# Second attention: scores as one plain fp32 product, and three kinds of copies on ScalarE

## The edit

The scores become one plain fp32 product of `queries` and `key_heads`; the high and low parts, and the subtractions that made the low ones, are gone, and GpSimd writes one masked copy of the keys for each unit. ScalarE normalises the tokens (a scale of `rstd` and a bias `recentre`, which is -mean times rstd), copies the context rows and copies the values out of PSUM; VectorE did these. The value bias isn't added to the values: setup multiplies it with `w_out` on TensorE and adds it to the output bias.

```diff
@@ -1780,22 +1780,18 @@
...
-    queries = sb("queries", [P, MT])
-    queries_hi = [sb(f"queries_hi{j}", [P, GU, 2, S], F32R) for j in range(2)]
-    queries_lo = [sb(f"queries_lo{j}", [P, GU, 2, S], F32R) for j in range(2)]
-    keys = sb("keys", [P, MT])
-    keys_hi = [sb(f"keys_hi{j}", [P, GU, S], F32R) for j in range(2)]
-    keys_lo = [sb(f"keys_lo{j}", [P, GU, S]) for j in range(2)]
+    queries = [sb(f"queries{j}", [P, GU, 2, S]) for j in range(2)]
+    keys = [sb(f"keys{j}", [P, GU, S]) for j in range(2)]
     values = [sb(f"values{j}", [P, GU, 4, VW]) for j in range(2)]
-    key_heads_hi = [sb(f"key_heads_hi{i}", [P, HH, S], F32R) for i in range(2)]
-    key_heads_lo = [sb(f"key_heads_lo{i}", [P, HH, S], F32R) for i in range(2)]
+    key_heads = [sb(f"key_heads{i}", [P, HH, S]) for i in range(2)]
     negmax = [sb(f"negmax{i}", [P, HH]) for i in range(2)]
...
@@ -1830,8 +1828,7 @@
         @block.gpsimd
         def _(pool):
             for j in range(2):
-                nc.gpsimd.memset(queries_hi[j][:].bitcast(F32), 0.0)
-                nc.gpsimd.memset(queries_lo[j][:].bitcast(F32), 0.0)
+                nc.gpsimd.memset(queries[j][:], 0.0)
                 nc.gpsimd.memset(heads[j][:], 0.0)
                 nc.gpsimd.memset(values[j][:], 0.0).then_inc(cleared, 1)
             pool.wait_ge(cleared, 2)
@@ -1843,21 +1840,31 @@
         def _(act):
             factors_scalar(act)
 
+        @block.tensor
+        def _(pe):
+            pe.wait_ge(wide_ready, 2)
+            nc.tensor.matmul(p_bias, b_value_wide[:], w_out[:], start=True, stop=True).then_inc(bias_made, 1)
+
         @block.vector
         def _(vec):
             factors_vector(vec)
+            nc.vector.scalar_tensor_tensor(recentre[:], mean, -1.0, rstd, ALU.mult, ALU.mult)
             nc.vector.tensor_tensor(fold[:], ident[:, 0:S], ident[:, S:P], ALU.add).then_inc(step_ready, 1)
             vec.wait_ge(step_ready, 1)
             nc.vector.tensor_reduce(head_mask[:], fold[:].rearrange("p (j d) -> p j d", d=DH1), AX.X, ALU.add)
             vec.wait_ge(weights_in, 16 * len(loads))
-            nc.vector.tensor_scalar(w_out[:], w_out[:], gates[:, 1:2], None, ALU.mult)
-            nc.vector.tensor_scalar(b_out[:], b_out[:], gates[:, 1:2], None, ALU.mult)
+            nc.vector.tensor_scalar(w_out[:], w_out[:], gates[:, 1:2], None, ALU.mult).then_inc(wide_ready, 1)
+            nc.vector.tensor_copy(b_value_wide[:], b_value[:].broadcast_to([P, P])).then_inc(wide_ready, 1)
+            nc.vector.tensor_scalar(b_out[:], b_out[:], gates[:, 1:2], None, ALU.mult).then_inc(step_ready, 1)
+            vec.wait_ge(step_ready, 2)
+            vec.wait_ge(bias_made, 1)
+            nc.vector.tensor_tensor(b_out[:], p_bias, b_out[:], ALU.add)
 
 
...
@@ -1885,15 +1892,13 @@
             for u in range(GU):
                 if exists(g, NM):
                     k = GU * g + u
-                    pe.wait_ge(key_heads_ready, 2 * (k + 1))
+                    pe.wait_ge(key_heads_ready, k + 1)
                     if u == 0:
-                        pe.wait_ge(queries_lo_ready, 2 * (g + 1))
+                        pe.wait_ge(queries_ready, 2 * (g + 1))
                     if exists(g - 1, NM) or u >= 2:
                         pe.wait_ge(shifted_ready, k - 1)
-                    o, q_hi, k_hi = p_scores[u % 2][:], queries_hi[j][:, u, :, :], key_heads_hi[u % 2][:]
-                    nc.tensor.matmul(o, q_hi, k_hi, start=True, stop=False)
-                    nc.tensor.matmul(o, q_hi, key_heads_lo[u % 2][:], start=False, stop=False)
-                    nc.tensor.matmul(o, queries_lo[j][:, u, :, :], k_hi, start=False, stop=True).then_inc(scores_made, 1)
+                    nc.tensor.matmul(p_scores[u % 2][:], queries[j][:, u, :, :], key_heads[u % 2][:],
+                                     start=True, stop=True).then_inc(scores_made, 1)
                 gt, ut = unit_before(g, u, 2)
                 if exists(gt, NM):
                     k = GU * gt + ut
...
@@ -1997,25 +2002,39 @@
                         act.wait_ge(values_made, 2 * (g + 1))
                     nc.scalar.copy(ctxT[:], p_turn[:].rearrange("p (b s) -> p b s", s=S).unsqueeze(2)
                                    .broadcast_to([P, GU, 2, S])).then_inc(ctxT_ready, 1)
+                if u == 1 and exists(g + 2, NM):
+                    for t in range(TT):
+                        tile = bass.ds(TT * (g + 2) + t, 1)
+                        nc.scalar.activation(normed[:, t, :], x_sb[:, tile, :], ACT.Identity, scale=rstd[:, tile], bias=recentre[:, tile])
+                    nc.scalar.copy(ctx_rows[:], ctx_sb[:, bass.ds(TT * (g + 2), TT), :]).then_inc(normed_ready, 1)
                 if u == 2 and nxt:
                     act.wait_ge(queries_made, g + 2)
                     if exists(g - 1, NM):
                         act.wait_ge(scores_made, GU * g)
-                    if exists(g, NM):
-                        act.wait_ge(queries_lo_ready, 2 * (g + 1))
-                    nc.scalar.activation(queries[:], p_turn[:], ACT.Identity, bias=b_query[:]).then_inc(queries_hi_ready, 1)
                     for half in range(2):
                         rows = slice(half * S, half * S + S)
-                        nc.scalar.activation(queries_hi[1 - j][rows, :, half, :], p_turn[rows, :], ACT.Identity,
-                                             bias=b_query[rows, :]).then_inc(queries_hi_ready, 1)
+                        nc.scalar.activation(queries[1 - j][rows, :, half, :], p_turn[rows, :], ACT.Identity,
+                                             bias=b_query[rows, :]).then_inc(queries_ready, 1)
                 if u == 3 and nxt:
                     act.wait_ge(keys_made, g + 2)
                     if exists(g - 1, NM):
-                        act.wait_ge(key_heads_ready, 2 * GU * g)
-                    if exists(g, NM):
-                        act.wait_ge(keys_lo_ready, g + 1)
-                    nc.scalar.activation(keys[:], p_turn[:], ACT.Identity, bias=b_key[:]).then_inc(keys_hi_ready, 1)
-                    nc.scalar.activation(keys_hi[1 - j][:], p_turn[:], ACT.Identity, bias=b_key[:]).then_inc(keys_hi_ready, 1)
+                        act.wait_ge(key_heads_ready, GU * g)
+                    nc.scalar.activation(keys[1 - j][:], p_turn[:], ACT.Identity, bias=b_key[:]).then_inc(keys_ready, 1)
+                if u in (4, 6) and nxt:
+
+                    n = 2 * (g + 1) + (u - 4) // 2
+                    act.wait_ge(values_made, n + 1)
+                    if exists(g - 1, NM):
+                        act.wait_ge(heads_made, GU * g)
+                    for jj in range(2):
+                        rows = slice(jj * S, jj * S + S)
+                        for half in range(2):
+                            cut = slice(half * S, half * S + S)
+                            src = p_values[rows, :, cut].rearrange("p b (i jj d) -> p b i jj d", i=4, jj=2)[:, :, :, jj, :]
+                            at = half * 2 * DH1 + jj * DH1
+                            last = nc.scalar.copy(values[1 - j][rows, 2 * (u - 4):2 * (u - 4) + 4, :, at:at + DH1], src)
+                            if half:
+                                last.then_inc(values_ready, 1)
 
         over_groups(act, steps)
 
@@ -2035,14 +2054,11 @@
                 if exists(gk, NM):
                     k = GU * gk + uk
                     if uk == 0:
-                        pool.wait_ge(keys_lo_ready, gk + 1)
+                        pool.wait_ge(keys_ready, gk + 1)
                     if exists(gk - 1, NM) or uk >= 2:
                         pool.wait_ge(scores_made, k - 1)
-                    for heads_of, part in ((key_heads_hi[uk % 2], keys_hi[jk][:, uk, :].bitcast(F32)),
-                                           (key_heads_lo[uk % 2], keys_lo[jk][:, uk, :])):
-                        nc.gpsimd.tensor_tensor(heads_of[:], part.unsqueeze(1).broadcast_to([P, HH, S]),
-                                                head_mask[:].unsqueeze(2).broadcast_to([P, HH, S]),
-                                                ALU.mult).then_inc(key_heads_ready, 1)
+                    nc.gpsimd.tensor_tensor(key_heads[uk % 2][:], keys[jk][:, uk, :].unsqueeze(1).broadcast_to([P, HH, S]),
+                                            head_mask[:].unsqueeze(2).broadcast_to([P, HH, S]), ALU.mult).then_inc(key_heads_ready, 1)
 
         over_groups(pool, steps)
 
@@ -2079,55 +2095,12 @@
                             p_heads[rows, :, half * w:half * w + w].rearrange("p i (jj d) -> p i jj d", jj=2),
                             rsums[uv % 2][rows, :, :].unsqueeze(3).broadcast_to([S, 4, 2, DH1]),
                             ALU.mult).then_inc(heads_ready, 1)
-                if u == 3 and nxt:
-
-                    vec.wait_ge(queries_hi_ready, 3 * (g + 2))
-                    if exists(g - 1, NM):
-                        vec.wait_ge(scores_made, GU * g)
-                    for half in range(2):
```

(56 more changed lines are left out.)

## The computation

```python
def _L1_xattn_ref(q, k, v, wq, bq, wk, bk, wv, bv, wo, bo):
    qh = (q @ wq + bq).reshape(b, -1, H, HD).transpose(0, 2, 1, 3)
    kh = (k @ wk + bk).reshape(b, -1, H, HD).transpose(0, 2, 1, 3)
    vh = (v @ wv + bv).reshape(b, -1, H, HD).transpose(0, 2, 1, 3)
    scores = jax.nn.softmax(jnp.einsum('bhqd,bhkd->bhqk', qh, kh), axis=-1)
    attn = jnp.einsum('bhqk,bhkd->bhqd', scores, vh)
    concat = attn.transpose(0, 2, 1, 3).reshape(b, -1, H * HD)
    return concat @ wo + bo
...
x = x + jnp.tanh(g_xattn[1]) * _L1_xattn_ref(_layernorm(x, axis=-1), ctx_1024, ctx_1024, ...)
```

## Where the time went without the edit

| | |
|---|---|
| time of three runs | 2410.73 us median, 2410.15 to 2413.3 |
| the profiled execution | 2413.27 us, its span 2411.5 us |
| mean granted TensorE clock over the span | 0.878 of full speed |
| first and last score product of the second attention (L1894) begin at | 1440.9 and 1914.8 us |
| busy in 1600 to 1700 us, of 100 us | TensorE 86.54, VectorE 86.02, ScalarE 50.59, GpSimd 62.24 us |
| granted clock in 1600 to 1700 us | 0.90 |
| VectorE, low part of the queries (L2089), 64x512, x32 | 1554 ns each |
| VectorE, low part of the keys (L2097), 128x512, x16 | 745 ns each |
| VectorE, values (L2112), 64x128, x128 | 285 ns each |
| ScalarE, copy of the turned exponentials (L1982), 128x512, x128 | 586 ns each |
| GpSimd, masked keys, high and low (L2043), 128x512, x256 | 1103 and 1096 ns each |

### Profiler output for the unedited kernel

The page is one execution under the profiler, slowest core; times in us unless marked ns, Lnnn a source line. Parts: engine busy times, 40 slices in busy tenths (PEclk is TensorE's granted clock), DMA queues, the critical chain, the costliest instruction groups (busy, mean ns, idle before and its releaser), DMA issues. The chain is left out here.

```text
span 2411.5 us, 48660 instructions
## 1 busy us (share of the span) xinstructions
PE 1906.7 (79%) x13949; PEld 1779.6 (74%) x13949; DVE 1627.5 (67%) x4089; ACT 1429.1 (59%) x4218; POOL 1292.9 (54%) x1526
## 2 busy tenths in 40 slices
PE   2699999999999999926999628888888832229990
PEld 2699999999999999925999617777777732229990
DVE  4577778787777787752555368888888735546662
ACT  2588888888888788904777414444444420027760
POOL 3233346363636364653555556556555527758885
PEclk9799999999999999967999858888888955559995
DMA  9999700000000000005777440000000031138767
GB/s 202 159 167 163 124 1 19 4 17 4 18 4 18 4 18 4 17 24 180 220 218 216 128 116 1 1 0 0 0 0 0 1 119 49 49 103 245 238 200 215
DMA packets 197784, 196.98 MB, mean 82 GB/s; under 512 B 17774, under 2 KB 168837, under 8 KB 197456
## 3 DMA queue, kind: packets, MB, share of 16 engines
q1 hardware_dynamic: 163120, 152.30, 27.0%
q0 software_dynamic: 17696, 33.89, 4.3%
q10 hardware_dynamic: 16768, 8.39, 1.6%
HBM read 119.26 MB, written 81.29 MB: 83 GB/s over the span
## 5 line engine op out<-in xcount | busy, mean ns | idle before, releaser
L1021 POOL TENSOR_TENSOR a_probs<-a_exps,a_rsums 128x512 f32<-128x512 f32 x256 | 266.5, 1041 | 403.7 <-DVE a_rsums L919 397.8
L892 ACT ACTIVATE a_exps<-a_p_scores,a_negmax 128x128 f32<-128x128 f32 x1024 | 364.6, 378 | 0.9 <-DVE a_negmax L923 0.9
L777 PE MATMUL a_p_scores<-a_kvT,a_queries 128*128 128x128 f32 x2048 | 272.2, 276 | 0.0
L777 PEld LDWEIGHTS a_p_scores<-a_kvT,a_queries 128*128 128x128 f32 x2048 | 252.9, 193 | 0.0
L2043 POOL TENSOR_TENSOR a_key_heads_hi<-a_keys_hi,a_head_mask 128x512 fp32r<-128x512 f32 x128 | 141.2, 1103 | 193.8 <-PE a_p_scores L1896 177.7
L928 DVE TENSOR_TENSOR a_probsT_lo<-a_p_probsT,a_probsT_hi 128x512 fp32r<-128x512 f32 x256 | 177.2, 692 | 77.2 <-ACT a_probsT_hi L877 75.6
L892 ACT ACTIVATION_READ_ACCUMULATOR a_exps<-a_p_scores,a_negmax 128x1 f32 x1024 | 220.9, 216 | 0.0
L923 DVE TENSOR_REDUCE a_negmax<-a_p_scores 128x4 f32<-128x512 f32 x256 | 174.7, 682 | 55.4 <-PE a_p_scores L777 49.8
L877 ACT CAST a_probsT_hi<-a_p_probsT 128x512 fp32r<-128x512 f32 x256 | 151.3, 591 | 81.7 <-PE a_p_probsT L786 81.0
L1916 PE MATMUL a_p_heads<-a_values,a_expsT 128*128 128x34 f32 x1024 | 140.7, 285 | 64.2 <-DVE a_heads L2077 63.1
L1916 PEld LDWEIGHTS a_p_heads<-a_values,a_expsT 128*128 128x128 f32 x1024 | 136.8, 208 | 71.5 <-issue 69.5
(11 more groups left out here) (344 smaller groups left out, 6281.2 us busy)
## 6 DMA issues: line engine op xcount, KB each, us to landing
m0x_weights<-m_weights_dram SPq DMA_DIRECT2D x71, 514.5 KB, 3.5
rows_dram<-a_blank SPq DMA_DIRECT2D x64, 520.0 KB, 11.6
m1x_weights<-m_weights_dram SPq DMA_DIRECT2D x71, 384.0 KB, 3.5
m0x_rows<-rows_dram SPq DMA_DIRECT2D x71, 130.0 KB, 2.1
m1x_rows<-rows_dram SPq DMA_DIRECT2D x71, 130.0 KB
m0c_pairs<-pairs_dram SPq DMA_DIRECT2D x32, 256.0 KB, 4.5
m1c_pairs<-pairs_dram SPq DMA_DIRECT2D x32, 256.0 KB, 6.2
ctx_sb<-in_ctx_dram ACTq DMA_DIRECT2D x8, 512.0 KB, 15.6
```

The source lines that it names most:

```text
L777: last = nc.tensor.matmul(p_scores[u % 2][:, i, :], queries[:, 4 * half + i, b, :, :], kvT[j][:, b, :, :], start=True, stop=True)
L892: last = nc.scalar.activation(exps[u % 2][:, i, :], p_scores[u % 2][:, i, :], ACT.Exp, bias=negmax[u % 2][:, i:i + 1], accum_out=sums[u % ...
L1021: nc.gpsimd.tensor_tensor(probs[us % 2][:], exps[us % 2][:], rsums[us % 2][:].unsqueeze(2).broadcast_to([P, 4, P]), ALU.mult).then_inc(pro ...
```

## A guess before measuring

In the second attention TensorE has most to do, and VectorE starves it once in each group. Gains of 62 + 34 us less 20 and 9 give about 67 us, so 2343 us, between 2318 and 2366 us.

## On the chip

Run time went down by 3.5%.

The changed kernel takes 2324.76 us, the median of four runs (2321.56 to 2330.64), where the kernel before takes 2410.44 us (2409.65 to 2413.3). The ratio is 0.9645, with a 95% interval of 0.9624 to 0.9666: 85.7 us less. The profiled execution took 2321.56 us, with a span of 2319.8 us and a mean granted clock of 0.898.

The account below looks back on a forecast made before the run.

Parts of the forecast that it names:

- The idle time: Second attention: TensorE's wait for the divided heads, one stall in 14 of 16 groups, goes; 62 us gained.
- The return at half speed: Second attention, behind each stall: products taking twice as long go; 2.4 us each time, 34 us gained.
- The plain product: Second attention's scores: holds TensorE some 0.95 us against 0.78 us for three short ones; 20 us lost over 128 units.
- ScalarE, with the normalisation ahead of the queries: Second attention: ScalarE normalises behind the context copy and reaches the queries some 0.7 us late; 8 to 10 us lost.

Follow-up runs that it names:

- spare maximum: The changed kernel plus a VectorE maximum over context rows that nothing reads, 7.1 us at each group's fourth unit; 2416.98 us, 0.9985 of the kernel before.

## Afterwards

### Why the prediction was right, and where its sizes were off

The prediction added up four terms: 62 us of idle time and 34 us of slow work behind it go, 20 us of a dearer product and 9 us of a late ScalarE come, 67 us in all. The change won 85.7 us.

**The main cause.** Before, VectorE did the low parts of the queries and then the normalisation and a copy in one block of 7 us in each group. The division of the head products stood behind it, and TensorE waited 61.9 us for it over the loop (the stretch from the first to the last score product, 473.8 us before and 388.2 us after) and returned at half speed. The change took the low parts away and moved the rest. A spare VectorE block of 7.1 us put into the changed kernel, with nothing else undone, brought the same wait back (55.1 us) and the time to 0.9985 of that before; the agreement is closer than the parts are, as the plain product's 18 us stayed in.

**The idle time, predicted 62 us: right.** The wait for the divided heads was 61.9 us before and doesn't stand in the list after.

**The return at half speed, predicted 34 us: right for each regular stall, 9 us too small over the loop, the largest miss.** The loop became 85.6 us shorter, although the plain product takes 18 us more (128 times 0.14) and the waits for ScalarE's queries rose by 2.4 us (0.6 to 3.0). With 61.9 us of idle time taken off, 85.6 + 18 + 2.4 - 61.9 leaves about 44 us. The trace bears it out: in the stretches of the loop before at a granted clock of 0.50 TensorE was busy 85.9 us, and at full speed that work takes half as long, so 43 us were lost. In the changed kernel's loop the clock never falls. One of these stalls in the kernel before, in windows of 4 us (the length, then busy time and instructions of TensorE's products, its weight loads, VectorE, ScalarE and GpSimd, then the granted clock):

```profile
1637.00:1641.00 4.00, 3.64 (x30) 3.22 (x28) 3.94 (x5) 1.54 (x3) 3.86 (x4) 1.00 0.00 0
1641.00:1645.00 4.00, 0.00 (x0) 0.01 (x1) 3.84 (x9) 0.71 (x2) 1.39 (x2) 0.81 0.00 0
1645.00:1649.00 4.00, 3.98 (x19) 4.00 (x19) 3.59 (x11) 1.02 (x2) 0.00 (x0) 0.50 0.00 0
1649.00:1653.00 4.00, 4.00 (x28) 3.56 (x28) 2.86 (x8) 1.22 (x2) 2.04 (x2) 0.84 0.00 0
1653.00:1657.00 4.00, 4.00 (x33) 3.68 (x32) 3.78 (x14) 1.81 (x3) 3.11 (x4) 1.00 0.00 0
```

The granted clock is 1.00 up to the stall, 0.81 in the mean of the empty window, 0.50, the lower level of 1.2 GHz, in the whole of the next one, in which TensorE is busy 3.98 of 4 us, and 0.84 in the one after. Products there take twice as long: in the half-speed window eight head products took 1.90 us, in a unit without a stall 0.98. TensorE worked at half speed for 5.3 us here, which cost 2.6 us; the prediction had 2.4 us for each of 14 stalls. The 13 stalls of this kind cost 33.8 us. What the prediction left out lies at the two ends of the loop, 9.1 us, of which 6.8 us are one stretch of 13.6 us at half speed behind the first pause for the divided heads, of 2.48 us:

```profile
1458.30 1.11 PE L1916 MATMUL a_p_heads<-a_values,a_expsT 128*128 128x34 f32 x8 [2.48 <-DVE a_heads L2077]
```

```profile
1459.20:1472.70 13.50, 13.49 (x55) 11.93 (x54) 8.45 (x24) 3.07 (x5) 4.83 (x5) 0.50 0.01 2
```

**The plain product, predicted 20 us against: right, and it is real.** It holds TensorE 0.92 us against 0.78 us. With three short products put back into the changed kernel (their low parts left out) the loop was 11.1 us shorter; the remainder was met in part by ScalarE, for whose queries TensorE then waited 8.1 us in place of 3.0.

**ScalarE, with the normalisation ahead of the queries, late by 0.7 us in a group, predicted 8 to 10 us against: right in kind, too large.** It came to 3.0 us in all, 2.4 us more than before; the longest single wait is 0.7 us, most are about 0.2 us. These 6.6 us, the 9 us of the half speed and the 2 us of the product are the gap between 67 us forecast and 85.7 us measured, but for about 1 us.

**What the prediction didn't see.** It priced the stall as one sum and didn't ask what each half of the change would win alone. The halves don't add up: the moves to ScalarE alone gave 0.9615 of the time before, the plain product alone 0.9603, both together 0.9645, with intervals that overlap. Either one brings the block below what the buffers take in (two low parts of 1.10 us are left with the moves alone, four tiles of 0.34 us and a copy of 0.42 us with the product alone); the second has nothing left to win, and the moves make the queries late. And it gave GpSimd no part in the block's length. With half of GpSimd's masked keys left out of the kernel before, and all of VectorE's work kept, the block fell from 7.1 to 3.8 us and the time to 0.9731: about half of the length was a collision of the two engines.

### What to carry to other kernels

An engine in the middle of a pipeline may have time to spare on average and still stall the others by one long run of its list: look for the longest block between two services of the pipeline and hold it against what the buffers take in; here 3.6 us cost 11 us of the loop and 7.1 us cost 85. Two remedies of one stall don't add up, so price each alone; here the product alone would have done it. And when the stalled engine is TensorE, add the slow work after the pause to the pause: here 43 us to 62.

### What the runs showed of the hardware

VectorE's operations from SBUF to SBUF and GpSimd's slow each other down. The normalisation took 857 ns a tile in the kernel before, 489 ns with half of the masked keys left out, and 342 ns in the kernel with the plain product alone. The first two are means of two lengths: with half of the masked keys left out, the first tile of a group's four ran beside a masked key and took 951 to 954 ns, the other three ran with no GpSimd instruction beside them and took 331 to 338 ns. In both kernels, over 1500 to 1800 us (minimum, median, maximum in ns), before first:

```profile
L2127 DVE TENSOR_SCALAR a_normed<-x_sb,mean,rstd x40: 332/1008/1079, 1516.6 to 1794.9; 128x128 f32 x40
```

```profile
L2126 DVE TENSOR_SCALAR a_normed<-x_sb,mean,rstd x48: 331/335/954, 1507.9 to 1797.0; 128x128 f32 x48
```

In the stall of the kernel before, the two masked keys that began beside the low parts of the queries took 1.50 and 1.49 us, the next two, beside the normalisation, 1.10 and 1.04:

```profile
1635.99 3.25 DVE L2089 TENSOR_TENSOR a_queries_lo<-a_queries,a_queries_hi 64x512 fp32r<-64x512 f32 x2
...
1637.20 1.50 POOL L2043 TENSOR_TENSOR a_key_heads_hi<-a_keys_hi,a_head_mask 128x512 fp32r<-128x512 f32 x1
...
1638.66 1.49 POOL L2043 TENSOR_TENSOR a_key_heads_lo<-a_keys_lo,a_head_mask 128x512 fp32r<-128x512 f32 x1
...
1640.29 1.10 POOL L2043 TENSOR_TENSOR a_key_heads_hi<-a_keys_hi,a_head_mask 128x512 fp32r<-128x512 f32 x1
...
1641.35 1.04 POOL L2043 TENSOR_TENSOR a_key_heads_lo<-a_keys_lo,a_head_mask 128x512 fp32r<-128x512 f32 x1
```

So which side loses differs: beside the low parts it is both, beside the normalisation nearly VectorE alone.

The spare maximum over one SBUF tensor left GpSimd's masked keys at 1042 ns. The Trainium skill says in "SBUF — State Buffer", section "Who interferes with whom", that a VectorE instruction with two SBUF inputs contends with a GpSimd instruction that reads SBUF, and that one with a single SBUF input, outside certain modes, doesn't; the low parts of the queries, which have two, agree with it (1612 ns against 739), and so does the spare maximum. The normalisation has one SBUF input and was slowed all the same; the section counts its operation, `tensor_scalar`, among those that can enter such a mode, and no run here shows whether it did.

Short pauses mostly left the clock alone, but not always. With half of the masked keys left out of the kernel before, the waits of TensorE over 1500 to 1800 us were these, at a granted clock of 1.00 in all three windows of 100 us:

```profile
PE a_p_heads L1916 <- DVE a_heads L2076: 19.8, 33, 1.1
```

```profile
1600.00:1700.00 100.00, 92.67 (x656) 79.89 (x656) 88.48 (x232) 55.31 (x94) 37.76 (x35) 1.00 0.00 0
```

With the moves to ScalarE alone, TensorE paused about 1.1 us once in each group for the queries; behind one of these pauses, of 1.14 us, the clock fell to 0.50 for 6.8 us, and behind the same pause of the other groups between 1500 and 1800 us it stayed at 1.00:

```profile
1706.25 1.12 PE L1950 MATMUL a_p_turn<-a_ctxT,a_w_key 128*128 128x512 f32 x2 [1.14 <-ACT a_queries_hi L2027]
```

```profile
1707.60:1714.40 6.80, 6.80 (x28) 6.18 (x28) 3.53 (x8) 3.77 (x9) 2.04 (x2) 0.50 0.00 0
```

So the length of a pause alone doesn't say whether the clock falls.
